# Second attention of a two-layer network: the split of each query tile's maxima moves from VectorE to GpSimd, their turn is placed one item later, and GpSimd issues their row stores

### What is the reference?

```python
x = L0_attn_x
x = _layernorm(x + _L0_attn_ref(x, ...))
x = _layernorm(x + _L0_ffn_ref(x, ...))
x = _layernorm(x + _L1_attn_ref(x, L1_attn_w_attn, L1_attn_w_proj, L1_attn_embk, L1_attn_embv))
x = _layernorm(x + _L1_ffn_ref(x, ...))

def _L1_attn_ref(x, w_attn, w_proj, embk, embv):
    q, k, v = jnp.split(x @ w_attn, 3, axis=2)        # each then (B, H, T, d)
    rel = jnp.tril(idx[:, None] - idx[None, :])
    rk, rv = embk[rel], embv[rel]                     # indices past the end take the last row
    att = jnp.einsum('bhtd,bhsd->bhts', q, k) * scale + jnp.einsum('bhtd,tsd->bhts', q, rk)
    att = jnp.where(causal, att, -jnp.inf)
    att = jax.nn.softmax(att, axis=-1)
    y = jnp.einsum('bhts,bhsd->bhtd', att, v) + jnp.einsum('bhts,tsd->bhtd', att, rv)
    return y @ w_proj
```

### What does the change do?

The copy to bf16, the subtraction and the addition that make f_MR are now GpSimd instructions; VectorE only writes f_NEG, which has two buffers. The "m" item stands behind rels[2] in place of ahead of it. GpSimd, not SyncE, waits for the turned rows and issues their two stores.

```diff
--- before.py
+++ after.py
@@ -636,6 +636,7 @@
     o_copied, o_inverse, dve_chain = sem(pre + "o_copied"), sem(pre + "o_inverse"), sem(pre + "dve_chain")
     set_up, setup_loaded, set_pe = sem(pre + "set_up"), sem(pre + "setup_loaded"), sem(pre + "set_pe")
     pads, stacked = sem(pre + "pads"), sem(pre + "stacked")
+    neg_ready, max_steps = sem(pre + "neg_ready"), sem(pre + "max_steps")
     r_stored = [sem(pre + f"r_stored{i}") for i in range(4)]
     r_loaded = [sem(pre + f"r_loaded{i}") for i in range(8)]
     p_stored = [sem(pre + f"p_stored{i}") for i in range(4)]
@@ -669,7 +670,7 @@
                   + [("b", p + 1, t, h) for h in range(QUAD)] for t in range(4)] if -1 <= p < NU - 1 else [[]] * 4
         rels = [[("r", p + 2, t, hp) for hp in range(2)] for t in range(4)] if -2 <= p < NU - 2 else [[]] * 4
         m = [("m", p + 1, 0, 0)] if -1 <= p < NU - 1 else []
-        return scores[0] + scores[1] + rels[0] + scores[2] + rels[1] + scores[3] + m + rels[2] + rels[3]
+        return scores[0] + scores[1] + rels[0] + scores[2] + rels[1] + scores[3] + rels[2] + m + rels[3]
 
     lead = period_items(-2) + period_items(-1)
     at_step = [[[], [], []] for _ in steps]
@@ -705,7 +706,8 @@
         REL = [sb(f"REL{i}", [P, QUAD, MAXPOS]) for i in range(4)]
         OT = [sb(f"OT{i}", [P, BLK]) for i in range(2)]
         MX = [sb(f"MX{i}", [P, QUAD, 5]) for i in range(2)]
-        NEG, NHI, NLO = sb("NEG", [P, QUAD]), sb("NHI", [P, QUAD], BF16), sb("NLO", [P, QUAD], BF16)
+        NEG = [sb(f"NEG{i}", [P, QUAD]) for i in range(2)]
+        NHI, NLO = sb("NHI", [P, QUAD], BF16), sb("NLO", [P, QUAD], BF16)
         MR = [sb(f"MR{i}", [P, QUAD, 4]) for i in range(2)]
         MT, REC = sb("MT", [16, 2, P], BF16), sb("REC", [P, 4, QUAD])
         EK, EV, EKL, EVL = sb("EK", [P, 2, D]), sb("EV", [P, 2, D]), sb("EKL", [P, D]), sb("EVL", [P, D])
@@ -775,11 +777,6 @@
                 skew = bass.AP(tensor=PS.tensor, offset=ps_slot[g] * P * QUAD * BAND + 1,
                                ap=[[QUAD * BAND + 1, P], [BAND, QUAD], [1, MAXPOS]])
                 sp.dma_start(REL[g % 4][:, :, :], skew).then_inc(p_loaded[g % 4], 16)
-
-            def store_rows(u):
-                sp.wait_ge(item_taken, number[("m", u, 0, 0)] + 1)
-                for part in range(2):
-                    sp.dma_start(QS[u % 4][SROWS + part:SROWS + part + 1, :, :], MT[:, part, :]).then_inc(m_loaded, 16)
 
             for t, d in ((EK, "ek_rev"), (EV, "ev_rev")):
                 sp.dma_start(t[:, :, :], src[d].rearrange("(k p) e -> p k e", p=P)).then_inc(setup_loaded, 16)
@@ -824,7 +821,6 @@
                 if bias:
                     load_bias(p + 2, 1)
                 if probs:
-                    store_rows(p + 1)
                     store_probs(p + 1, 3)
                 if bias:
                     store_bias(p + 2, 2)
@@ -834,6 +830,13 @@
 
         @block.gpsimd
         def _(pool):
+            def store_rows(u):
+                if u >= 4:
+                    pool.wait_ge(st_ready, 2 * (last_far[u - 4] + 1))
+                pool.wait_ge(item_taken, number["m", u, 0, 0] + 1)
+                for part in range(2):
+                    pool.dma_start(QS[u % 4][SROWS + part:SROWS + part + 1, :, :], MT[:, part, :]).then_inc(m_loaded, 16)
+
             for n, (t, value) in enumerate(((PAD[:, :, 0:P], BIG), (PAD[:, :, P:2 * P], 0.0), (KS[0][SROWS:SROWS + 2, :, :], 1.0),
                                             (KS[1][SROWS:SROWS + 2, :, :], 1.0), (EVR[:, :, :], 0.0))):
                 if n:
@@ -841,6 +844,21 @@
                 pool.memset(t, value).then_inc(set_up, 1)
             for done in finished:
                 pool.sem_clear(done)
+            pool.wait_ge(set_up, 5)
+            for g in range(4 * NU):
+                u, t = g // 4, g % 4
+                if u >= 2 and t == 0:
+                    pool.wait_ge(item_ready, number["m", u - 2, 0, 0] + 1)
+                    pool.wait_ge(pb_done, 16 * (u - 1))
+                pool.wait_ge(neg_ready, g + 1)
+                nc.gpsimd.tensor_copy(NHI[:, :], NEG[g % 2][:, :]).then_inc(max_steps, 1)
+                pool.wait_ge(max_steps, 2 * g + 1)
+                nc.gpsimd.tensor_tensor(NLO[:, :], NEG[g % 2][:, :], NHI[:, :], ALU.subtract).then_inc(max_steps, 1)
+                pool.wait_ge(max_steps, 2 * g + 2)
+                nc.gpsimd.tensor_tensor(MR[u % 2][:, :, t], NHI[:, :], NLO[:, :], ALU.add).then_inc(max_ready, 1)
+                pool.wait_ge(max_ready, g + 1)
+                if t == 3:
+                    store_rows(u)
 
         @block.tensor
         def _(pe):
@@ -1007,10 +1025,9 @@
                                                    ALU.add, ALU.max, MX[g % 2][:, k, 4:5]).then_inc(item_taken, 1)
                     if k == QUAD - 1:
                         dve.wait_ge(item_taken, n + 1)
-                        ch.step(nc.vector.tensor_reduce(NEG[:, :], MX[g % 2][:, :, 4 - far:5], AX_X, ALU.max, negate=True))
-                        ch.step(nc.vector.tensor_copy(NHI[:, :], NEG[:, :]))
-                        ch.step(nc.vector.tensor_tensor(NLO[:, :], NEG[:, :], NHI[:, :], ALU.subtract))
-                        nc.vector.tensor_tensor(MR[u % 2][:, :, t], NHI[:, :], NLO[:, :], ALU.add).then_inc(max_ready, 1)
+                        if g >= 2:
+                            dve.wait_ge(max_ready, g - 1)
+                        nc.vector.tensor_reduce(NEG[g % 2][:, :], MX[g % 2][:, :, 4 - far:5], AX_X, ALU.max, negate=True).then_inc(neg_ready, 1)
                 elif kind == "m":
                     if u:
                         dve.wait_ge(m_loaded, 32 * u)
```

### What does the profiler show before the change?

The page is one execution under the profiler, slowest core; times in us unless marked ns, Lnnn a source line. Parts: engine busy times, 40 slices in busy tenths (PEclk is TensorE's granted clock), DMA queues, the critical chain, the costliest instruction groups (busy, mean ns, idle before and its releaser), DMA issues. The chain is left out here.

```text
span 3519.1 us, 54981 instructions
## 1 busy us (share of the span) xinstructions
PE 3122.7 (89%) x19126; PEld 1280.2 (36%) x19282; DVE 2617.3 (74%) x5086; ACT 2327.0 (66%) x4211; POOL 262.5 (7%) x725
## 2 busy tenths in 40 slices
PE   9669999999999999997993898989989898989776
PEld 6412222222222222225771444444444444444422
DVE  7678888888888888854773768696869686866423
ACT  3237777777777777784551576767676767677544
POOL 0220000000000000004651000000000000000021
PEclk9769999999999999999996899999999999999989
DMA  5520101010101010000337979797979788885101
GB/s 182 168 69 10 40 11 41 11 41 11 40 10 40 10 40 10 6 1 7 103 120 220 307 239 296 252 313 241 301 239 306 245 278 270 272 277 181 51 12 48
DMA packets 339861, 468.06 MB, mean 133 GB/s; under 512 B 28208, under 2 KB 315024, under 8 KB 336528
## 3 DMA queue, kind: packets, MB, share of 16 engines
q1 hardware_dynamic: 339024, 463.10, 40.2%
q10 hardware_dynamic: 576, 1.57, 0.2%
HBM read 249.31 MB, written 214.70 MB: 132 GB/s over the span
## 5 line engine op out<-in xcount | busy, mean ns | idle before, releaser
L571 DVE TENSOR_REDUCE b_MX<-b_pS 128x2 f32<-128x1024 f32 x1024 | 1207.4, 1220 | 178.8 <-PE b_pS L462 174.4
L554 ACT ACTIVATE b_PT<-b_pST 128x512 f32<-128x512 f32 x2048 | 1058.6, 602 | 284.8 <-PE b_pST L490 284.8
L490 PE MATMUL b_pST<-b_QS,b_KS 98*128 98x512 bf16 (+1 forms) x1900 | 580.1, 386 | 7.4 <-ACT b_PT L554 7.3
L502 PE MATMUL b_pO<-b_PT,b_V 128*32 128x512 f32 x4096 | 546.6, 606 | 16.2 <-ACT b_PT L554 16.1
L1000 DVE TENSOR_REDUCE f_MX<-f_pS 128x1 f32<-128x512 f32 (+3 forms) x896 | 472.6, 583 | 98.0 <-PE f_pS L870 95.9
L963 ACT ACTIVATE f_PT<-f_pST 128x768 f32<-128x768 f32 (+3 forms) x480 | 340.3, 718 | 304.2 <-PE f_pST L908 301.2
L966 ACT ACTIVATE f_PT<-f_pST 128x1024 f32<-128x1024 f32 (+2 forms) x448 | 371.0, 865 | 82.9 <-PE f_pST L896 81.4
L490 PEld LDWEIGHTS b_pST<-b_QS,b_KS 98*128 98x128 bf16 (+1 forms) x2048 | 157.3, 97 | 639.1 <-ACT b_PT L554 517.9
L462 PE MATMUL b_pS<-b_KS,b_QS 64*128 64x512 bf16 x2048 | 336.4, 395 | 56.1 <-DVE b_MX L571 20.9
L1006 DVE CUSTOM_DVE_ANT_0 f_BD<-f_pS,f_BD 128x384 f32<-128x384 f32 (+2 forms) x512 | 256.3, 529 | 144.7 <-PE f_pS L876 123.5
L870 PE MATMUL f_pS<-f_KS,f_QS 96*128 96x512 bf16 (+3 forms) x896 | 279.6, 354 | 56.5 <-DVE f_RB L996 28.6
(11 more groups left out here) (192 smaller groups left out, 2910.5 us busy)
## 6 DMA issues: line engine op xcount, KB each, us to landing
f_BD<-RS SPq DMA_DIRECT2D x128, 768.0 KB, 5.2
PS<-f_BD SPq DMA_DIRECT2D x112, 768.0 KB, 5.5
RS<-f_RB SPq DMA_DIRECT2D x128, 512.0 KB, 6.1
f_REL<-PS SPq DMA_DIRECT2D x128, 512.0 KB, 8.8
QKS<-a_PARTS SPq DMA_DIRECT2D x32, 384.0 KB, 4.4
b_QS<-QKS SPq DMA_DIRECT2D x384, 32.0 KB, 2.0
QKS<-m_PARTS SPq DMA_DIRECT2D x32, 384.0 KB, 4.4
f_QS<-QKS SPq DMA_DIRECT2D x192, 64.0 KB, 5.4
```

Of the source, the lines that this page charges most:

```text
L490: nc.tensor.matmul(bank[:, :], KS[u // UNITS % 2][rows, h, j * P:(j + 1) * P], QS[u % 4][rows, h, :], start=True, stop=True).then_inc(st_r ...
L502: ins = nc.tensor.matmul(pO[DP * h:DP * (h + 1), :], V[pair % 2][:, j, DP * h:DP * (h + 1)], PT[s % PTS][:, h, :], start=(j == 0), stop=(j ...
L554: nc.scalar.activation(PT[s % PTS][:, h, :], pST[n % ST_BANKS][:, :], ACT.Exp).then_inc(st_taken, 1)
L571: nc.vector.tensor_reduce(part, pS[n % S_TILES][:, :, :], AX_X, ALU.max).then_inc(item_taken, 1)
```

### How long did it take before?

| | us |
|---|---|
| median of the runs | 3522.8 |
| the profiled execution: time | 3520.98 |
| its span in the profile | 3519.1 |
| TensorE (PE) busy | 3122.7 (89%) |
| VectorE (DVE) busy | 2617.3 (74%) |
| ScalarE (ACT) busy | 2327.0 (66%) |
| GpSimd (POOL) busy | 262.5 (7%) |

### What happened to the run time?

Faster: a run takes 1.6% less time than it did.

The changed kernel took 3464.06 us (median of four runs, 3461.23 to 3464.94), beside 3523.35 us for the kernel before in the same comparison: ratio 0.9836, 95% interval 0.9822 to 0.985, 59.3 us less. The profiled execution of the changed kernel took 3464.51 us and has a span of 3462.6 us.

What follows compares the result with a forecast made beforehand. TensorE was taken to set the second attention's pace, held up by score banks VectorE must empty. 28 us at the turn plus 30 at the far scores, less 20 given back, made 3522.8 - 38 = 3485 us, range 3464 to 3510.

Steps and rivals of the forecast that it cites:

- VectorE's small instructions lie on the path: Second attention: three small instructions per query tile, 73 us in all, delay the next bank VectorE empties when TensorE lacks banks.
- 30 of the 47 us of waits for banks ahead of the far scores: Second attention, far scores: about 30 of the 47 us TensorE idles until VectorE empties a bank would go.
- the whole wait at the turn goes: Turn of the maxima: TensorE's whole 28 us wait for f_MR would go, the turn standing behind two more score items.
- 20 us are given back as waits for ScalarE's exponentials: Transposes of the next unit's first key step: TensorE arrives earlier, f_MR later, so 20 us of saving reappears as waiting.
- The premise: Split on GpSimd: with hand-overs, f_MR comes some 0.2 to 0.4 us later than on VectorE.
- the row stores are worth about nothing: SyncE's queue: taking the row stores off it would be worth about nothing, because their consumer comes several key steps later.
- their consumer comes several key steps later: Row stores: the work needing the stored rows comes several key steps later, so moving the stores gains about nothing.
- the 58 us before the give-back: Second attention: expected saving of 28 us at the turn and about 30 us at the far scores, before subtracting 20 us.
- The way to the other side: Later f_MR and slowed VectorE cost 32 units about 1.5 us each beyond VectorE's saving, near 3535 us; slower: chance 0.06.

### Why the time fell, and where the prediction held and failed

**The main cause.** TensorE sets the pace in the second attention and was held up at two places: ahead of the far scores by VectorE, which split the maxima before it emptied the next score bank, and at the turn of the maxima (TensorE's transpose of f_MR). A third stood close behind: row stores that sat ready in SyncE's queue. The change takes time off all three. TensorE's waits for banks ahead of the far scores fell from 50.9 to 16.4 us and its wait at the turn from 30.1 to 13.0 us, and the rows did not become the next wait. None of the parts is worth much alone. The split alone on GpSimd gave 19 us (3501.8 against 3520.7), the later turn alone 8 us (3513.2 against 3521.7), the row stores alone an unresolved 4 us (3516.8 against 3520.7, ratio 0.999, interval 0.9978 to 1.0002): 31 us in sum, 34 by the ratios, where all three together gave 59.3 us. Taken out of the whole, each costs about twice what it gave alone or more: with VectorE's three instructions put back as a load 42.5 us were lost (3506.6), with the row stores back in SyncE's queue 41.8 us (3505.9), with the turn back at its old place 19.3 us (3483.3). These kernels were timed beside the kernel before in another comparison than the changed one; by the ratios to the kernel before the three are 42, 39 and 18 us.

**That VectorE's small instructions lie on the path: right.** The prediction took 73 us off VectorE and expected 30 of the 47 us of waits for banks ahead of the far scores to go. The idle time there fell from 52.9 to 19.8 us. Putting three such instructions back on VectorE, with results that nobody reads, brought the two waits from 16 to 61 us and cost 42.5 us of time.

**That the whole wait at the turn goes: the mechanism right, the size off.** Behind two more score items TensorE was to wait there no more. The wait for f_MR was 28.2 us and is 11.9 us: 16 us gained where 28 were counted. Two more items ahead of the turn don't cover it always; TensorE still waited for f_MR in 17 of 31 turns. The place matters: with the turn back, the wait was 39.8 us.

**That 20 us are given back as waits for ScalarE's exponentials: failed.** The prediction took this size from no row. The transposes' waits for the band's exponentials went down, from 17.1 to 12.3 us; the waits of the scores with keys on the partitions for banks that ScalarE's other exponentials empty rose only from 14.9 to 17.4 us. The premise was right in size: in one unit the exponentials began 0.89 us behind the start of f_NEG before (2306.41 to 2307.30) and 1.08 us after (2291.53 to 2292.61), 0.2 us later. But the waits did not grow with it. No run lengthened f_MR's path by itself. The nearest pair are two kernels with the later turn: with VectorE splitting and SyncE's stores the transposes waited 13.6 us, with GpSimd splitting and storing and VectorE loaded by as much 10.4 us. How much later f_MR could come is open.

**That the row stores are worth about nothing: failed, and this hid behind a true observation.** In the kernel before TensorE waited 1.9 us for the rows, and moving the stores alone indeed changed nothing that could be resolved. The step that failed is "their consumer comes several key steps later" (a key step computes scores with keys on the partitions, their exponentials and the product with the values): at seven places in the stage, one for each group of four units behind the first, the key steps are few, and SyncE held the ready stores for some 8 us before (2180.4 to 2188.8) behind a load that waited for its own store to land. There, too, TensorE stopped for 1.93 us: the slack was already used up. What the split and the turn save brings TensorE to those rows earlier, while SyncE's load stays where it was: counted from the first f_NEG, it was issued after 275.7 us in the kernel before and after 275.5 us with split and turn, where f_MT was ready 6 us earlier. With the split alone the wait for rows was 15.0 us, with split and turn 32.9 us in seven stops of up to 5.3 us, and the kernel with both was no faster than with the split alone (3505.9 and 3501.8).

The Trainium skill's "DMA: Bandwidth & Descriptors", section "Anatomy of one DMA — SWDGE (gpsimd) path", says that a semaphore wait happens on the issuing sequencer before dispatch, not in the DMA engines. The trace of the kernel with split and turn agrees for SyncE: the rows, ready at 2170.4 us, were issued at 2184.6, right behind a load whose wait for a landing had held SyncE. The same page, section "Issuing engines are not separate DMA queues", says that issuing from several engines saves only the time to initiate the transfer, which is usually small. Here what was saved was not the 0.6 us of issuing a store but its wait of up to 14.2 us behind another load in the queue; the row stores' place was worth 42 us beside the other two parts, and the measurement decides.

**The clock adds to each stop.** With split and turn but SyncE's stores, the granted clock fell from 1.00 to 0.50 during a stop of 5.3 us of TensorE and stayed there for some 6 us of work. Over its whole stage TensorE was busy 1183.5 us for the 8198 matmuls that took 1162.7 us in the changed kernel, 20.9 us more at a granted clock of 0.96 against 0.98, beside 36.8 us more idle time. The profiled executions differ by more than the medians (51.5 and 41.8 us), so these sizes are those of one pair, and no run changed the clock by itself. "TensorE: Matmul & The Clock Gate" of the Trainium skill, section "HAM oscillation", describes waits for data that make the matmuls behind them start at the lower clock; the trace agrees.

**The sum.** 38 us forecast, 59.3 measured. The far scores came as forecast (33 us of idle time for 30). Two terms missed upward, and one the other way: 20 us of give-back that did not come, row stores that were counted as nothing, and 28 us at the turn of which 16 came. One term was not in the sum at all: the prediction counted idle time alone, while of the 64.7 us that the stage became shorter 50.5 were idle time and 14.2 were busy time of TensorE for the same recorded matmuls. That the 58 us before the give-back look like the 59.3 measured is therefore partly chance. The way to the other side, a later f_MR and a slower VectorE, did not come about; its figure of 3535 us also does not follow from its own words, as 32 x 1.5 us beyond what VectorE saves would be near 3571 us.

### What carries over to other kernels?

A wait that the trace shows as small can be the next limit: compare when a transfer's data is ready with when its queue issues it, and count how much slack the consumer has left, before taking time off the stages ahead. A transfer whose data is ready should not stand in a queue behind one that waits for a landing. Where several stops lie one behind the other, parts tried one by one look small (4, 8 and 19 us) and are worth 59 us together, so they have to be judged by taking each out of the whole.

### What did the runs show of the hardware?

- Three dependent instructions of 128x4 cost 17% more on GpSimd than on VectorE: 186 + 197 + 203 ns against 170 + 163 + 166 ns, and in one unit the time from the start of f_NEG to the start of the exponentials grew by only 0.2 us.
- GpSimd beside VectorE did not slow VectorE's main instructions: the far maxima took 585 ns on average before and 584 after, the band items 531 and 530, the relative copies 685 and 686. The Trainium skill's "GPSIMD Engine Reference", section "Key points", names contention with VectorE's instructions of two SBUF inputs or in a two-port mode; the main instructions here read PSUM. The one trace with VectorE's small instructions beside GpSimd's (the load put back on VectorE) may show a little of it: the third, which reads two SBUF tiles while GpSimd subtracts two, took 178 ns (median, 161 to 206), where the like instruction took 166 ns (165 to 168) in the kernel before. The tile it writes is laid out differently, so the cause is not shown.
- A 4 KB row store from SBUF to SBUF issued by GpSimd occupied the issuer 0.506 us and landed in 3.4 us (medians), by SyncE 0.583 us and 3.3 us.
- During a stop of TensorE of 5.3 us the granted clock fell from 1.00 to 0.50, its lower level, and it was at 1.00 again after some 6 us in which TensorE was busy almost throughout.
